# Attention on one core: score places of two PSUM banks, single banks for maxima, one exponential for two heads

### What is the reference?

```python
# L0: 16 heads of 16; a masked score is 0, not minus infinity
scores = jnp.einsum('bthd,bshd->bhts', q, k) * jnp.tril(ones)
attn = softmax(scores / T ** 0.5, axis=-1)
# L1: 16 heads, no mask, a difference of two score products
score = softmax(attn1 - lam * attn2, axis=-1)
# L2: 16 heads, causal, with a rotary part shared by all heads
scores = (einsum(q, k) + einsum(qr, kr)[:, None]) / scale
attn = softmax(where(mask, -inf, scores), -1)
```

### What was edited?

PSUM in the attentions is divided anew. Scores get two places of two banks each (banks 3 to 6, PAIRS = 2), and a score pair waits for the exponential of the pair two before. ScalarE issues one exponential for both heads of a pair, over two banks, where there were two; `exp_done` counts pairs. Maxima get three single banks (0 to 2, SLOTS = 3). A `max` job takes two of them one after the other, each head's product with its own wait and its own `slot_ready`, and VectorE reads each head by itself. `mtr` and `otr` take one. GpSimd clears the masked halves of two heads in one select. The steps and their order are the same.

```diff
-RING2 = 3
-SLOTS = 2
+PAIRS = 2
+SLOTS = 3
...
+TAKES = {"max": 2, "mtr": 1, "otr": 1}
...
-                        for j in (2 * q, 2 * q + 1):
...
+                        tile = PT[:, u % SETS, 2 * q:2 * q + 2, off:off + P]
+                        pool.wait_ge(L.exp_done, g * L.n_exp + (NP * u + q + 1))
...
-            def max_pair(L, n, slot, off):
+            def max_pair(L, n, slots, off):
...
                 for h in range(2):
                     rows = slice(HALF * h, HALF * h + SROWS)
-                    ins = mm(bank(2 * slot + h, w), QR[rows, t0 + tb * P:t0 + (tb + 1) * P], KR[rows, t0 + s0:t0 + s0 + w],
+                    if slots[h][1]:
+                        pe.wait_ge(L.slot_free, slots[h][1])
+                    ins = mm(bank(slots[h][0], w), QR[rows, t0 + tb * P:t0 + (tb + 1) * P], KR[rows, t0 + s0:t0 + s0 + w],
                              start=True, stop=not masked)
+                    if not masked:
+                        ins.then_inc(L.slot_ready, 1)
...
-                    if step[0] in ("max", "mtr", "otr"):
-                        n = ring.next()
-                        if n > SLOTS:
+                    if step[0] in TAKES:
+                        slots = []
+                        for _ in range(TAKES[step[0]]):
+                            n = ring.next()
+                            slots.append(((n - 1) % SLOTS, n - SLOTS if n > SLOTS else None))
+                        slot = slots[0][0]
+                        if step[0] != "max" and slots[0][1]:
                             pe.wait_ge(L.slot_free, n - SLOTS)
...
-                        n = HG * u + 2 * q + 1
-                        if n >= RING2:
-                            pe.wait_ge(L.exp_done, group * L.n_exp + (n - RING2 + 1))
-                        dst = [bank(4 + (n - 1 + h) % RING2, CH - off) for h in range(2)]
+                        n = NP * u + q
+                        if n >= PAIRS:
+                            pe.wait_ge(L.exp_done, group * L.n_exp + (n - PAIRS + 1))
+                        dst = [bank(SLOTS + 2 * (n % PAIRS) + h, CH - off) for h in range(2)]
...
-                                for j in (2 * q, 2 * q + 1):
-                                    n = HG * u + j
-                                    act.wait_ge(L.score_ready, g * L.n_exp + (n + 1))
...
+                                n = NP * u + q
+                                act.wait_ge(L.score_ready, g * (2 * L.n_exp) + 2 * (n + 1))
+                                if q == 0 and u >= SETS:
+                                    act.wait_ge(L.pv_done, g * L.n_unit + (u - SETS + 1))
+                                b = SLOTS + 2 * (n % PAIRS)
+                                src = PS[:, b * CH:(b + 2) * CH].rearrange("p (h t) -> p h t", h=2)[:, :, 0:CH - off]
+                                sc.activation(PT[:, u % SETS, 2 * q:2 * q + 2, off:CH], src, ACT.Exp).then_inc(L.exp_done, 1)
...
-                            src = PS[:, 2 * slot * CH:(2 * slot + 2) * CH].rearrange("p (h t) -> p h t", h=2)[:, :, 0:w]
-                            ins = v.reduce_max(MP[:, i, c, x:x + NP * BPC + 1:NP * BPC], src, AX.X)
-                        ins.then_inc(L.slot_free, 1)
+                        for h in range(2):
+                            n = ring.next()
+                            dve.wait_ge(L.slot_ready, n)
+                            src = bank((n - 1) % SLOTS, w)
...
+                            else:
+                                ins = v.reduce_max(MP[:, i, c, y:y + 1], src, AX.X)
+                            ins.then_inc(L.slot_free, 1)
```

More of the change, by code:

```diff
@@ L95, in __init__ @@
         self.n_unit = len(self.units)
-        self.n_exp = HG * self.n_unit
+        self.n_exp = NP * self.n_unit
         self.masked = [u for u in range(self.n_unit) if self.diagonal(u)]
-        self.mask_no = {u: HG * n for n, u in enumerate(self.masked)}
-        self.n_mask = HG * len(self.masked)
+        self.mask_no = {u: NP * n for n, u in enumerate(self.masked)}
+        self.n_mask = NP * len(self.masked)
         self.plan()
-        ring = lambda steps: sum(s[0] in ("max", "mtr", "otr") for s in steps)
+        ring = lambda steps: sum(TAKES[s[0]] for s in steps if s[0] in TAKES)
         self.r_first, self.r_stage = ring(self.first), ring(self.stage)
@@ L517, in rows_of @@
                 for step in steps:
-                    if step[0] in ("max", "mtr", "otr"):
-                        ring += 1
+                    if step[0] in TAKES:
+                        ring += TAKES[step[0]]
                     if step[0] == "mtr":
@@ L898, in max_pair @@
                             rows = slice(HALF * h, HALF * (h + 1))
-                            ins = mm(bank(2 * slot + h, P, w - P), IDP[rows, r, :], MKP[rows, r, :], start=False, stop=r == 1)
-                ins.then_inc(L.slot_ready, 1)
+                            ins = mm(bank(slots[h][0], P, w - P), IDP[rows, r, :], MKP[rows, r, :], start=False, stop=r == 1)
+                            if r == 1:
+                                ins.then_inc(L.slot_ready, 1)
             def attention_steps(L, steps, group, base):
@@ L905, in attention_steps @@
                 for step in steps:
-                    if step[0] in ("max", "mtr", "otr"):
-                        n = ring.next()
-                        if n > SLOTS:
+                    if step[0] in TAKES:
+                        slots = []
[4 more added lines that the diff above has]
+                        if step[0] != "max" and slots[0][1]:
                             pe.wait_ge(L.slot_free, n - SLOTS)
-                        slot = (n - 1) % SLOTS
                     if step[0] == "rest":
@@ L920, in attention_steps @@
                             pe.wait_ge(L.stack_in, (tb // BPC + 1 if L.causal else NC) * STACK_DMAS)
-                        max_pair(L, job, slot, (group + nxt) % 2 * NP * T)
+                        max_pair(L, job, slots, (group + nxt) % 2 * NP * T)
                     if step[0] == "mtr":
                         pe.wait_ge(L.neg_ready, (group + step[2]) * NC + step[1] + 1)
-                        nc.tensor.transpose(bank(2 * slot, P)[0:2 * NP * BPC], MX[:, step[1], :], IDF[:]).then_inc(L.slot_ready, 1)
+                        nc.tensor.transpose(bank(slot, P)[0:2 * NP * BPC], MX[:, step[1], :], IDF[:]).then_inc(L.slot_ready, 1)
                     if step[0] == "otr":
@@ L927, in attention_steps @@
                         for i in range(BPC):
-                            ins = nc.tensor.transpose(bank(2 * slot, P, i * P), OS[:, i * P:(i + 1) * P], IDF[:])
+                            ins = nc.tensor.transpose(bank(slot, P, i * P), OS[:, i * P:(i + 1) * P], IDF[:])
                         ins.then_inc(L.slot_ready, 1)
@@ L1309, in attention_steps @@
                 for step in steps:
-                    if step[0] in ("max", "mtr", "otr"):
+                    if step[0] in ("mtr", "otr"):
                         n = ring.next()
@@ L1344, in attention_steps @@
                             dve.wait_ge(L.max_rows_in, count * ROW_DMAS)
-                        src = bank(2 * slot, P)[0:2 * NP * BPC]
+                        src = bank(slot, P)[0:2 * NP * BPC]
                         v.tensor_scalar(MRH[:], src, -1.0, None, ALU.mult).then_inc(L.rows_high, 1)
@@ L1353, in attention_steps @@
                         cell = group * NC + c
-                        src = bank(2 * slot).rearrange("p (b j d) -> p b j d", b=BPC, j=HG)
+                        src = bank(slot).rearrange("p (b j d) -> p b j d", b=BPC, j=HG)
                         b0 = BPC * c
```

34 lines of the change are left out of this document (13 added, 21 removed).

### What does the profiler show before the change?

How to read it: one execution, slowest core, us unless ns; L and a number is a source line. 1 busy time by engine, 2 the same in 40 slices (tenths; PEclk the granted TensorE clock), 3 DMA queues, 4 the chain that set the end, 5 groups by cost and what they waited for, 6 DMA issues and landing times.

```text
span 3146.1 us, 43346 instructions
## 1 busy us (share of the span) xinstructions
PE 2554.6 (81%) x14390; PEld 1184.3 (38%) x14390; DVE 1856.7 (59%) x3767; ACT 1348.4 (43%) x2646; POOL 208.4 (7%) x642
## 2 busy tenths in 40 slices
PE   6788888879999996877787887786846888888885
PEld 4433333325565562222222222224333444444434
DVE  5657666624545436677787777708546656565507
ACT  3146555551111120666676766641202444444451
POOL 2211120200000000000000000000000111111010
PEclk9668878768999996899999999958856989999898
DMA  6403030000000016002003000000682252332100
GB/s 207 82 1 42 2 41 2 2 1 17 1 1 1 11 64 127 1 1 36 6 1 41 1 1 1 1 14 14 179 202 73 57 88 60 78 74 62 43 1 27
DMA packets 73951, 130.82 MB, mean 42 GB/s; under 512 B 12531, under 2 KB 31731, under 8 KB 70131
## 3 DMA queue, kind: packets, MB, share of 16 engines
q1 hardware_dynamic: 73716, 127.97, 18.1%
HBM read 88.84 MB, written 38.27 MB: 40 GB/s over the span
## 4 chain that ended last, share of the span: by engine, by line
PE 67%; ACT 11%; DVE 11%; DMA 4%; issue 3%; SPq 3%; ACTq 0%; POOL 0%; DVEq 0%; POOLq 0%
PE PS L971 18%; PE PS L946 16%; PE PS L749 11%; ACT PF L1119 11%; PE PS L893 9%; PE PS L755 7%; PE PS L853 4%; DVE MP L1332 3%; SPq L486 2%; DVE JUNK L1327 1%; DVE QF L1174 1%; PE PS L928 1%; DMA QR<-MRL 1%; SPq L507 1%; DVE ST L1167 1%
## 5 line engine op out<-in xcount | busy, mean ns | idle before, releaser
L1119 ACT ACTIVATE PF<-PS 128x512 f32<-128x512 f32 (+3 forms) x2304 | 1168.7, 559 | 1081.2 <-PE PS L946 614.1
L1332 DVE TENSOR_REDUCE MP<-PS 128x2 f32<-128x1024 f32 (+3 forms) x832 | 946.9, 1162 | 362.2 <-PE PS L893 316.6
L946 PE MATMUL PS<-QR,KR 50*128 50x512 f32 (+3 forms) x2304 | 582.8, 502 | 331.7 <-ACT PF L1119 324.0
L971 PE MATMUL PS<-PF,VG 128*32 128x512 f32 (+3 forms) x4608 | 659.6, 649 | 3.5 <-POOL PF L700 3.5
L893 PE MATMUL PS<-KR,QR 48*128 48x512 f32 (+3 forms) x2304 | 559.2, 484 | 88.2 <-DVE MP L1327 44.2
L946 PEld LDWEIGHTS PS<-QR,KR 50*128 50x128 f32 x2304 | 243.5, 208 | 728.3 <-ACT PF L1119 683.1
L893 PEld LDWEIGHTS PS<-KR,QR 48*128 48x128 f32 x2304 | 247.4, 212 | 500.1 <-issue 220.3
L1327 DVE CUSTOM_DVE_ANT_0 JUNK<-PS,WA 128x512 bf16<-128x512 f32 (+3 forms) x512 | 290.7, 605 | 218.1 <-PE PS L893 176.7
L755 PE MATMUL PS<-RQ,RK 64*128 64x512 f32 (+3 forms) x1920 | 259.4, 377 | 0.0
L700 POOL TENSOR_SCALAR_AFFINE_SELECT PF<-PF 128x128 f32<-128x128 f32 x512 | 145.4, 292 | 1198.7 <-ACT PF L1119 1192.8
L749 PE MATMUL PS<-HT,WA 128*128 128x512 f32 x512 | 221.1, 592 | 0.0
(11 more groups left out here) (143 smaller groups left out, 1530.2 us busy)
## 6 DMA issues: line engine op xcount, KB each, us to landing
WA<-rope_scores SPq DMA_DIRECT2D x88, 256.0 KB, 3.1
rope_scores<-HT SPq DMA_DIRECT2D x28, 256.0 KB, 2.5
WC<-rope_scores SPq DMA_DIRECT2D x24, 256.0 KB, 3.1
QR<-parts_a_q SPq DMA_DIRECT2D x18, 256.0 KB, 11.7
KR<-parts_a_k SPq DMA_DIRECT2D x18, 256.0 KB, 14.9
QR<-parts_b_q SPq DMA_DIRECT2D x18, 256.0 KB, 11.3
KR<-parts_b_k SPq DMA_DIRECT2D x18, 256.0 KB, 14.8
QR<-parts_c_q SPq DMA_DIRECT2D x18, 256.0 KB, 12.8
```

The source lines that it names most:

```text
L946: ins = mm(dst[h], KR[rows, t0 + sb_ * P:t0 + (sb_ + 1) * P], QR[rows, t0 + c * CH + off:t0 + (c + 1) * CH], start=True, stop=not L.rope)
L971: ins = mm(PS[32 * j:32 * j + 2 * DH, 7 * CH + off:8 * CH], VG[:, sb_, j, :], PT[:, u % SETS, j, off:CH], start=first, stop=last, tile_pos ...
L1119: sc.activation(PT[:, u % SETS, j, off:CH], src, ACT.Exp).then_inc(L.exp_done, 1)
L1332: ins = v.reduce_max(MP[:, i, c, x:x + NP * BPC + 1:NP * BPC], src, AX.X)
```

### What were the times without the change?

| | |
|---|---|
| median of 3 runs | 3149.46 us |
| profiled execution | 3147.87 us, span 3146.1 us |
| TensorE busy | 2554.6 us, 81% |
| VectorE busy | 1856.7 us, 59% |
| ScalarE busy | 1348.4 us, 43% |
| GpSimd busy | 208.4 us, 7% |
| chain that ended last | TensorE 67%, ScalarE 11%, VectorE 11% |
| mean granted clock of TensorE | 0.869 of full |

### What did the forecast say?

TensorE was taken as the bound, stalled by score waits for a PSUM bank: -365 us for those, +97 given back by maxima, -60 by the clock, -328 in all, so 2,820 us, range 2,700 to 2,940.

### What happened to the run time?

Faster: a run takes 8.0% less time than it did.

The changed kernel takes 2885.43 us (median of 4 runs, 2878.44 to 2892.91) beside 3137.24 for the kernel before on the same chip: ratio 0.9199, 95% interval 0.9127 to 0.9270. Forecast were 2,820 us and a range of 2,700 to 2,940. The direction and the cause were right; the gain is 252 us (270 between the two profiled executions, span 2876.5 against 3146.1) where 328 were forecast. A median is over all runs of a kernel, while a ratio leaves out runs over 1.5% above the kernel's fastest, which matters above all for the changed kernel's repeat (three of its six runs).

The account below looks back on a forecast made before the run.

Parts of the forecast that it names:

- The bound: All three attentions: TensorE sets the pace, its score pairs waiting for a PSUM bank; two places take away 365 us.
- The wide exponential: ScalarE: one exponential for two heads saves 196 us of its busy time, hidden behind TensorE and worth nothing by itself.
- The ring of three: Max products in three single banks wait for VectorE's reads, giving back 58 us in L1, 13 and 5 in L0.
- The walk: Step-by-step timing of an L1 unit: second max product loses 0.15 us after two score pairs, 0.40 after one.
- the transposes: TensorE's transposes of the maxima wait longer for a fuller VectorE: 32 in L0 and L1 by 0.5 us, 16 us.
- The split reads: VectorE in L0 and L1: 512-element reads start every 0.60 us, costing 5 us where maxima stand alone.
- The clock: TensorE's low-clock stretches in L0 and L1 end sooner; half was taken, 59 us gained, bounds 0 and 118.
- The rival of a clock that falls in L1: Short waits before max products drop TensorE to 1.2 GHz throughout L1: slower, 3,269 us; chance 0.05.
- Nothing changes: Rival: waits for max banks replace the score waits, about 3,120 us at the worst; chance 0.05, shared with no effect.
- The signs that I named: Checks: score idle near zero, L1 unit 2.5 to 2.75 us, max idle some 80 us, L0 clock above 0.85.

Follow-up runs that it names:

- half reads: The changed kernel with VectorE taking the maxima of L0 and L1 over only the first half of each bank: 2713.58 us, ratio 0.8668.
- four single banks: The kernel before with only its maxima changed, to four single banks with each head read by itself: 3132.93 us, ratio 0.9994.
- the halves: The changed kernel with steps max, score, score, max, values in L0 and L1, and unmasked value products cut into two of 256 queries: 2828.29 us, ratio 0.8989.
- the order alone: The changed kernel with two scores and two maxima between value steps always as max, score, score, max in L0 and L1: 2844.85 us, ratio 0.9087.

### Why was the prediction right, point by point?

*The bound.* Right. The score waits were waits for a bank: with two places they fell from 324.0 to 12.3 us, with the old ring they came back (269.1, 321.1), and how many exponentials do the work does not matter. Two runs that differ in the score places alone are 296 us apart. L2 gained 95 us of 97. That it comes so near is in part luck: waits for VectorE's reads of L2 (L1336) now hold its max products for 14.7 us, and its clock rose from 0.95 to 0.97.

*The wide exponential.* Worth nothing by itself, as forecast; its busy time was mis-sized (68 us, not 196).

*The ring of three.* The term that was mis-sized: 97 us forecast for everything that the maxima give back. The profiled executions are 270 us apart. With 365 us of score waits gone and some 85 us from the clock (below), the maxima have taken some 180. This is a balance and not a measurement, and it is as good as those two figures.

The walk put 0.15 us on a unit with two score pairs between maxima and 0.40 on the other kind. The timelines show 2.69 - 2.34 = 0.35 and 2.94 - 2.34 = 0.60, 0.2 more on each. Two numbers in it were wrong. A read starts 0.53 us after its pair is issued (1506.95 to 1507.48), where I took 0.45, so the second product is due at 1.27 and not 1.19. And a product that has waited costs 0.42 us before the values can start, where one that runs beside its partner costs 0.22 (an estimate: the pair's 0.33 less the 0.11 by which I took the second to start later); I had 0.1 for the difference. The walk also took half of the units for each kind and left out the third. With 104, 70 and 26 units, L1 alone pays 104 x 0.35 + 70 x 0.60 + 26 x (3.90 - 2.67) = 110 us for the ring, where I had 236 x 0.28 = 66 before the share of the clock.

In L0 the forecast was smallest against what was found: half reads took 55 us off its units, some 20 of it by the clock (0.83 to 0.88), and I had 18 and part of the transposes. The transposes themselves were put too high: TensorE's waits for them went from 27.4 to 32.6 us, not up by 16.

*The split reads.* Right: 0.60 us from start to start, and four single banks cost nothing. An estimate from the figures of the Trainium skill ("VectorE: DVE Perf Modes", the TRN2 errata section) has them start 0.66 us apart. The row of 14 reads has 0.60, so the measurement decides against it here. That page says of SBUF's latency, not of PSUM's, that it shows between instructions.

*The clock.* Time at 1.2 GHz went from 2 x 0.26 x 572 = 297 to 2 x 0.17 x 498 = 169 us in L0, and from 171 to 45 in L1. That is 254 us less of 468, a little more than the half I took: less than half in L0, three quarters in L1. At the low level a unit costs 4.26 us against some 2.8, so a microsecond less there is worth 1 - 2.8 / 4.26 = 0.34, and 254 of them some 85 us, 25 more than forecast. The half was a choice between two bounds, and that it came near is luck. This part is read from two traces, not tested: no run held the clock apart from the waits, and L1's clock was 0.95 in the changed kernel's second trace and 0.90 with two exponentials.

The rival of a clock that falls in L1 is refuted for the changed kernel: it rose from 0.90 to 0.97 and 0.95. The Trainium skill ("TensorE: Matmul & The Clock Gate", the section on psum-queue depth-cycling) says that short idle times between groups of products, with banks cycled, make the clock swing. The pauses of the ring come in each unit of L1, and its clock held 0.97, but it was 0.90 in the run with two exponentials and the same ring; the traces neither bear the rule out nor exclude it.

*Shortfall.* The forecast's 328 us and the measured 252 are 76 apart: 83 more for the maxima, 25 less by the clock, and 18 because the two profiled executions lie further apart (270) than the medians. So two misses went against each other. One of the rivals' sums does not come out either: with 0.40 us on each of 416 units, *Nothing changes* gives 3148 - 365 + 166 = 2,949 us at the worst and not 3,120.

*The signs that I named.* One of them misled. I asked for idle before the max products of some 80 us, and the row says 53.7. The cost was more than that. The row counts a product as busy while its partner waits: busy time of L894 is up by 232 us, and 198 of them go when both products wait up front, while idle time of 150 us appears. The idle time of the weight loads (178.5 before, 500.3 after) is no better a measure: in each unit it holds the time of the value products, 0.84 us, which costs nothing. The unit's length was the honest sign. Forecast were 2.5 to 2.75 us; found were 2.70 in 104 units of L1, and 2.94 and 3.90, outside of it, in 96. The clock of L0 was to pass 0.85 and reached 0.83.

*What stays open.* How the 180 us split between units, transposes and the ends of chunks outside L1's units; what moves the clock of L0, which is lower with the halves than with the order alone; and what the clock gave by itself.

### What carries over to other kernels?

When one engine waits for another that is itself idle part of the time, count buffers before speed: a second place for the pair took away nearly the whole wait, a cheaper instruction gained nothing that could be measured. Banks taken from another ring to pay for it must be priced with the in-order engine's queue: a step that waits holds up all behind it, and a product that waits alone also loses its partner. Count every kind of unit in the step list before pricing such a ring: the rarest kind here, 26 of 200, paid 32 of 110 us. To spread the steps that use the short ring evenly, even at the price of more instructions, gave back part of what the ring had taken, in L1 above all (753 and 765 us to 709 to 715). Over the whole kernel it is 31 us by the ratios on one chip (0.9118 to 0.9019) and some 60 by the medians, of some 180.

### What did the runs show of the hardware?

- At the full clock, two max products issued together on the two halves of the array take 0.33 us to the next step; the second one issued alone takes 0.42 from its load.
- Exponentials of 512 elements that follow one another start about 0.55 us apart, though each lasts 0.60 (four in 2.25 us); one of 1024 lasts 1.02 (two in a row 1.94).
- Value products of 512 columns cut into two of 256 take 0.57 us from the start of a half to the next max product (1507.17 to 1507.74), 1.14 for both, against 0.99 for the whole (1508.65 to 1509.64): 0.15 us more in a unit.
